# Projecting the keys and values of two head groups in one 256-column product, one group ahead

**Profile.** One profiled execution on the slowest core, in us unless ns is written; L12 is line 12 of the kernel. 1 busy time (PEld: TensorE's weight loads), 2 busy tenths in 40 slices (PEclk: granted clock), 3 DMA queues, 4 the chain that ended last, 5 costly groups with the idle time before them and its releaser, 6 DMA issues. The chain is left out here.

```text
span 747.8 us, 15441 instructions
## 1 busy us (share of the span) xinstructions
PE 664.9 (89%) x4772; PEld 607.8 (81%) x4773; DVE 584.4 (78%) x1345; ACT 547.4 (73%) x1920; POOL 466.6 (62%) x636
## 2 busy tenths in 40 slices
PE   1877999999999999999999999999987639999994
PEld 0767899899889989988998999899976528888883
DVE  7588888798878888887888888777677688777771
ACT  4876888788877888888887888788876235666651
POOL 4676677677677667776776677677654223644533
PEclk9989999999999999999999999999999859999998
DMA  6100100010010001001010101000079151333222
GB/s 202 57 0 29 57 1 29 23 36 30 1 57 1 29 1 58 2 30 57 1 30 1 57 2 40 27 32 1 1 252 339 61 166 36 48 51 57 43 43 28
DMA packets 36327, 37.75 MB, mean 50 GB/s; under 512 B 2752, under 2 KB 31168, under 8 KB 36256
## 3 DMA queue, kind: packets, MB, share of 16 engines
q1 hardware_dynamic: 31840, 30.84, 12.6%
q0 software_dynamic: 4416, 6.03, 5.0%
HBM read 31.62 MB, written 5.24 MB: 49 GB/s over the span
## 5 line engine op out<-in xcount | busy, mean ns | idle before, releaser
L1122 POOL TENSOR_SCALAR shared<-shared,rsum 128x256 f32<-128x256 f32 x256 | 175.5, 696 | 40.3 <-DVE rsum L783 34.7
L560 ACT ACTIVATE shared<-s,nmax 128x256 f32<-128x256 f32 x256 | 120.7, 487 | 5.0 <-DVE nmax L778 5.0
L574 ACT ACTIVATE shared<-route_bank,head_w 128x512 f32<-128x512 f32 (+1 forms) x124 | 80.6, 682 | 43.5 <-PE route_bank L347 43.5
L788 DVE TENSOR_TENSOR pt_lo<-t,pt_hi 128x512 fp32r<-128x512 f32 x128 | 87.5, 684 | 24.6 <-ACT pt_hi L566 24.6
L1137 POOL TENSOR_SCALAR cq<-y 128x512 fp32r<-128x512 f16 x64 | 39.7, 620 | 106.8 <-DVE y L799 106.8
L566 ACT CAST pt_hi<-t 128x512 fp32r<-128x512 f32 x128 | 75.0, 586 | 38.6 <-PE t L335 38.5
L335 PE MATMUL t<-ident,shared 128*128 128x128 f32 x512 | 80.4, 280 | 19.7 <-DVE pt_lo L788 13.6
L1116 POOL TENSOR_TENSOR rstd<-rstd,half 128x6 f32<-128x6 f32 x64 | 86.8, 1357 | 5.3
L335 PEld LDWEIGHTS t<-ident,shared 128*128 128x128 f32 x512 | 58.5, 142 | 33.7 <-POOL shared L1122 25.0
L778 DVE TENSOR_REDUCE nmax<-s 128x2 f32<-128x512 f32 x128 | 84.4, 681 | 0.0
L751 DVE TENSOR_TENSOR start<-pj_a,rstd 128x512 f32<-128x512 f32 x61 | 42.2, 691 | 49.4 <-POOL rstd L1116 48.4
(11 more groups left out here) (244 smaller groups left out, 1919.5 us busy)
## 6 DMA issues: line engine op xcount, KB each, us to landing
expert_w<-in_w SPq DMA_DIRECT2D x24, 512.0 KB, 9.4
spare<-in_wT SPq DMA_DIRECT2D x16, 256.0 KB, 2.9
wp_raw<-in_wpT SPq DMA_DIRECT2D x16, 256.0 KB, 2.8
spare<-in_wT SPq DMA_DIRECT2D x16, 128.0 KB, 3.2
spare<-in_wkvT SPq DMA_DIRECT2D x16, 128.0 KB, 3.2
spare<-in_x SPq DMA_DIRECT2D x1, 1024.0 KB, 5.3
x_hat<-acc SPq DMA_DIRECT2D x1, 1024.0 KB, 4.5
out<-spare SPq DMA_DIRECT2D x1, 1024.0 KB, 7.9
```

The source lines that it names most:

```text
L560: e = act.activation(probs[:, st, h * S:(h + 1) * S], s_bank[st][:, h * S:(h + 1) * S], ACT.Exp, bias=nmax[:, st, h:h + 1], accum_out=psum ...
L574: m = act.activation(qk[:, at + c0:at + c0 + n], src[:, c0:c0 + n], ACT.Identity, scale=head_w[:, 2 * w:2 * w + 1], bias=head_w[:, 2 * w + ...
L788: dve.tensor_tensor(pt_lo[:, :, c], pt_bank[:].rearrange("p (n s) -> p n s", n=4), pt_hi[:, :, c].bitcast(F32), ALU.subtract).then_inc(ptl ...
L1122: m = pool.tensor_scalar(probs[:, st, c], probs[:, st, c], rsum[:, st, h:h + 1], 1.0, ALU.mult, ALU.mult)
```

**Starting point.**

| | before |
|---|---|
| time, median of 3 runs | 751.92 us (748.57 to 752.47) |
| time of the profiled execution | 749.63 us |
| its span | 747.8 us |
| mean granted TensorE clock | 0.971 of full speed |
| TensorE (PE) busy | 664.9 us, 89% of the span |
| VectorE (DVE) busy | 584.4 us, 78% |
| ScalarE (ACT) busy | 547.4 us, 73% |
| GpSimd (POOL) busy | 466.6 us, 62% |

**Task.**

```python
ln_out = _ln(hidden_states, ln_w, ln_b)
q  = _ln(_fp8_linear_pertensor(ln_out, wq,  wq_scale,  q_in_scale).reshape(b, s, g, hpg, d), qln_w, qln_b)
k  = _ln(_fp8_linear_pertensor(ln_out, wk,  wk_scale,  k_in_scale).reshape(b, s, g, d), kln_w, kln_b)
v  =     _fp8_linear_pertensor(ln_out, wv,  wv_scale,  v_in_scale).reshape(b, s, g, d)
core = _gqa(q, k, v).reshape(b, s, nh * d)              # self attention
qx = _ln(_fp8_linear_pertensor(ln_out, wqx, wqx_scale, qx_in_scale).reshape(b, s, g, hpg, d), qxln_w, qxln_b)
kx, vx = split(einsum('bsi,oi->bso', cond, w_kv_x))     # kx is layer-normed like k
xout = _gqa(qx, kx, vx).reshape(b, s, nh * d)           # attention to the context
out = fp8(concat([core, xout])) @ wproj                 # then x + tanh(g) * out, then the experts
# batch 4, 256 rows each, hidden 256, 8 groups of 2 query heads, head size 128, 8 experts, top 2
```

**Change tried.** The 256-column product takes one input and two adjacent weight blocks. In groups 0, 2, 4 and 6 the input of the keys (type 2) meets the key blocks of the next group and of the own group; in groups 1, 3, 5 and 7 the input of the values (type 3) meets the value blocks of the own group and of the next one (group 7 has no next, so its product has 128 columns). So 8 matmuls of 128 columns per row tile become 4 of 256. The values of group 0 have no earlier group: `project_v0` makes them in the start, by 32 matmuls of 128 columns, with weights loaded and split apart. Keys made ahead wait in `k_next`, values made ahead in a third column block of `v_hi` and `v_lo`. The squares, the roots and the scaling follow: three normed heads in even groups, one in odd ones, instead of two. To make room, the parts of keys and of context queries lose their second buffer, the separate buffer of the quantised rows (`y16`) becomes the rows' own (`y_bf`), and the row of zeros loses its own. The order of the operations inside `step` changes on all four engines, and the loop of SyncE's loads is unrolled.

```diff
+        def pair_of(v):
+            even = v // B % 2 == 0
+            return even, 0 if even else 2 * D, 2 * D if even else 0, (2 if v // B + 1 < G else 1) * D
...
             def project_kv(v, par, b, st, to=pj_b, free=None):
...
-                for typ, c0, o0 in ((2, 4 * D, 0), (3, 7 * D, 3 * D)):
-                    for i, (k, part) in enumerate(((0, 0), (0, 1), (1, 0), (1, 1))):
-                        pe.matmul(to[:, o0:o0 + D], xq[:, typ, k, t0:t0 + P],
-                                  w_ring[:, par, part, k, c0:c0 + D], start=i == 0, stop=i == 3)
+                even, o0, o1, n = pair_of(v)
+                for i, (k, part) in enumerate(((0, 0), (0, 1), (1, 0), (1, 1))):
+                    pe.matmul(to[:, o0:o0 + n], xq[:, 2 if even else 3, k, t0:t0 + P],
+                              w_ring[:, par, part, k, 4 * D + o0:4 * D + o0 + n], start=i == 0, stop=i == 3)
...
+            def project_v0(to, half):
+                for j in range(B):
+                    t0 = (B * half + j) * P
+                    for i, (k, part) in enumerate(((0, 0), (0, 1), (1, 0), (1, 1))):
+                        m = pe.matmul(to[:, j * D:(j + 1) * D], xq[:, 3, k, t0:t0 + P], v0_w[:, part, k, :], start=i == 0, stop=i == 3)
+                m.then_inc(v0_done, 1)
...
             pe.wait_ge(xq_y, 20)
+            pe.wait_ge(v0_ready, 1)
+            project_v0(pt_bank, 0)
+            pe.wait_ge(v0_split, 1)
             turn_probs(0, 0, 0)
...
             turn_heads(1, 1, 0)
+            pe.wait_ge(exp_done, 4)
+            project_v0(s_bank[1], 1)
             turn_heads(1, 1, 1)
...
                 if above(u, 1):
                     out_project(g2, p2, b2, u - 2, 1)
+                if below(u + 1):
+                    turn_heads(u + 1, bh, 1)
                 if above(u, 0):
                     values(u - 1, b1, 1)
                 turn_probs(u, 0, 0)
-                if below(u + 1):
-                    turn_heads(u + 1, bh, 1)
                 scores(u, b, 1, 0)
                 scores(u, b, 1, 1)
-                turn_probs(u, 0, 1)
                 if below(u + 2):
                     project_q(u + 2, pv, bv, 1)
+                turn_probs(u, 0, 1)
+                if below(u + 1):
+                    turn_heads(u + 1, bh, 2)
+                if below(u + 2):
                     project_kv(u + 2, pv, bv, 1)
                 values(u, b, 0)
                 if above(u, 0):
                     out_project(g1, p1, b1, u - 1, 0)
-                if below(u + 1):
-                    turn_heads(u + 1, bh, 2)
...
             def square_kv(v, b, st, src=pj_b):
-                for j in range(2):
+                even, _, _, n = pair_of(v)
+                for j in range(3 if even else 1):
...
-                act.copy(v_hi[:, b, st, :], src[:, 2 * D:4 * D]).then_inc(stats_ready, 1)
+                first, vs = (3 * D, D) if even else (D, D + n)
+                act.copy(v_hi[:, b, st, 0:vs], src[:, first:first + vs]).then_inc(stats_ready, 1)
...
             def normalise_kv(v, b, st, src=pj_b):
-                dve.tensor_tensor(qn[:, b % 2, st, 4 * D:6 * D].rearrange("p (n d) -> p n d", d=D),
-                                  src[:, 0:2 * D].rearrange("p (n d) -> p n d", d=D),
-                                  head_bc(rstd[:, st, 4:6], 2), ALU.mult)
-                dve.tensor_tensor(v_lo[:, b, st, :], src[:, 2 * D:4 * D], v_hi[:, b, st, :].bitcast(F32),
+                even, _, _, n = pair_of(v)
+                if even:
+                    dve.tensor_scalar(k_next[:, b, st, :], src[:, 0:D], rstd[:, st, 4:5], None, ALU.mult)
+                    dve.tensor_tensor(qn[:, b % 2, st, 4 * D:6 * D].rearrange("p (n d) -> p n d", d=D),
+                                      src[:, D:3 * D].rearrange("p (n d) -> p n d", d=D),
+                                      head_bc(rstd[:, st, 5:7], 2), ALU.mult)
+                else:
+                    dve.tensor_scalar(qn[:, b % 2, st, 5 * D:6 * D], src[:, 0:D], rstd[:, st, 4:5], None, ALU.mult)
+                first, vs = (3 * D, D) if even else (D, D + n)
+                dve.tensor_tensor(v_lo[:, b, st, 0:vs], src[:, first:first + vs], v_hi[:, b, st, 0:vs].bitcast(F32),
                                   ALU.subtract).then_inc(normkv_done, 1)
...
             def smooth(g, u, a):
...
-                    act.wait_ge(clip_done, n - 1)
+                    act.wait_ge(cq_done, n - 1)
...
             def step(g, par, b):            # VectorE; its `prepare` makes the weights of later groups
                 u = 4 * g + b
                 bv, bh = (b + 2) % B, (b + 1) % B
-                prepare(g, b, 0)
+                prepare(g, par, b, 0)
+                if below(u + 1):
+                    normalise_q(u + 1, bh, 1)
+                row_max(u, 0, 0)
+                if above(u, 0):
+                    probs_lo(u - 1, 1, 0)
+                if below(u + 1):
+                    normalise_kv(u + 1, bh, 1)
+                row_sum(u, 0, 0)
+                row_max(u, 0, 1)
+                split_heads(u, b, 2)
                 if above(u, 0):
                     quantise(u - 1, 0)
-                if below(u + 1):
-                    normalise_q(u + 1, bh, 1)
-                if above(u, 0):
-                    probs_lo(u - 1, 1, 0)
-                if above(u, 0):
-                    row_max(u, 0, 0)
-                if below(u + 1):
-                    normalise_kv(u + 1, bh, 1)
-                if above(u, 0):
-                    row_max(u, 0, 1)
-                if above(u, 0):
                     probs_lo(u - 1, 1, 1)
-                if above(u, 0):
-                    row_sum(u, 0, 0)
-                split_heads(u, b, 2)
...
```

More of the change, by code:

```diff
@@ L80, in attention @@
         QN = 2 * ST * NC_C * D
-        start = sb("start", [P, QN + NC_C * D // 2])
+        start = sb("start", [P, QN + (NC_C + 1) * D // 2])
         w_raw = spare[:].rearrange("p (k c) -> p k c", k=KT)
@@ L97, in attention @@
         ctx_raw = shared[:, 0:KT * T].rearrange("p (k t) -> p k t", k=KT)
[L98 to L101, removed]
+        qk_hi = sb("qk_hi", [P, 4 * HC], F32R)
+        qk_lo = sb("qk_lo", [P, 4 * HC], F32R)
+        k_next = sb("k_next", [P, B, ST, D])
+        v_hi = sb("v_hi", [P, B, ST, 3 * D], F32R)
+        v_lo = sb("v_lo", [P, B, ST, 3 * D], F32R)
         nmax = sb("nmax", [P, 2, 2])
@@ L108, in attention @@
         y_bf = sb("y_bf", [P, 2, 2 * S], BF16)
-        y16 = sb("y16", [P, 2, 2 * S], F16)
+        in_home = start[:, QN - NC_C * D:QN - NC_C * D + 2 * S].bitcast(BF16).rearrange("p (a c) -> p a c", a=2)
         cq = sb("cq", [P, 2, 2, 2 * S], F32R)
+        no_row = y_bf[:, 0, :].bitcast(F32)
+        v0_raw = shared[:, KT * T:KT * T + KT * D].rearrange("p (k d) -> p k d", k=KT)
+        v0_w = cq[:, 1, 0, :].rearrange("p (n k d) -> p n k d", n=2, k=KT)
         gate = sb("gate", [P, 4])
@@ L179, in input_part, with width, loaded_w, later_blocks @@
             i = m - 8
-            h = (y_bf, y16)[i % 2][:, i // 2 % 2, :]
-            return 17 + i, h.bitcast(BF16), h.bitcast(F16), xq[:, i % 4, i // 4:i // 4 + 1, t]
+            h = (y_bf, in_home)[i % 2][:, i // 2 % 2, :]
+            return 17 + i, h, h.bitcast(F16), xq[:, i % 4, i // 4:i // 4 + 1, t]
+        def width(g):
+            return (8 if g + 1 < G else 7) * D
+        def loaded_w(g):
+            return 16 * (6 * ((g + 2) // 2) + 5 * ((g + 1) // 2))
+        def later_blocks(g):
+            return (4, 5, 6) if g % 2 == 0 else (4, 6, 7) if g + 1 < G else (4, 6)
+        def home_of(b, i):
+            return ((b % 2) * HC, 2 * HC, 3 * HC)[i]
+        def pair_of(v):
+            even = v // B % 2 == 0
+            return even, 0 if even else 2 * D, 2 * D if even else 0, (2 if v // B + 1 < G else 1) * D
         def above(value, least):
@@ L210, in load_w @@
             def load_w(g):
[L211 to L215, removed]
+                both = ((0, wq_v, g * 2 * D, 2), (2, wq_v, g * 2 * D + 2 * G * D, 2))
+                if g % 2 == 0:
+                    own = ((4, wq_v, (g + 1) * D + 4 * G * D, 1), (5, wq_v, g * D + 4 * G * D, 1),
+                           (6, wkv_v, g * D, 1), (7, wkv_v, g * D + G * D, 1))
+                else:
+                    own = ((4, wkv_v, g * D, 1), (5, wkv_v, g * D + G * D, 1),
+                           (6, wq_v, g * D + 5 * G * D, 2 if g + 1 < G else 1))
+                for blk, src, at, n in both + own:
+                    sp.dma_start(w_raw[:, :, blk * D:(blk + n) * D], src[:, :, at:at + n * D]).then_inc(w_loaded, 16)
             def load_wp(g):
@@ L237, in _ @@
             load_x(2)
+            sp.dma_start(v0_raw, wq_v[:, :, 5 * G * D:5 * G * D + D]).then_inc(v0_loaded, 16)
             load_ctx(2)
             load_wp(0)
-            with sp.Fori(1, G) as g:
+            for g in range(1, G):
                 sp.wait_ge(w_ready, g)
-                sp.sem_inc(sync_gate, 1)
                 load_w(g)
                 sp.wait_ge(wp_ready, g)
```

(108 more changed lines are left out.)

103 lines of the change are left out of this document (57 added, 46 removed).

**Predicted.** The prediction took TensorE to set the pace in the units, busy 67.38 of 70 us, but not in the start. It summed 751.9 - 18.5 (products) + 4 (start) - 2 (balance) = 735 us, range 720 to 749.

**After the run.** Change in run time: -4.5%.

| | before | after |
|---|---|---|
| time, median | 751.23 us (748.57 to 752.47, 4 runs) | 716.86 us (715.48 to 719.06, 4 runs) |
| ratio to before | | 0.9553 (95% interval 0.9529 to 0.9577) |
| span of the profiled execution | 747.8 us | 717.3 us |
| TensorE busy, matmuls | 664.9 us, 4772 | 644.7 us, 4548 |
| TensorE idle (span less busy) | 82.9 us | 72.6 us |

The account below looks back on a forecast made before the run.

Parts of the forecast that it names:

- the other engines' higher load: In the units, VectorE's share rising from 0.84 to about 0.88, with a little more scaling, so some waits grow.
- the balance: In the units, shorter waits for probabilities' remainder (11.6 us) and scaled heads (7.7 us) against growing waits: 2 us gain.
- The product: In each row tile, four 256-column matmuls replace eight of 128, saving 0.33 us; 18.5 us over 56 row tiles.
- The start: From 40 to 60 us, not bound by TensorE; first values add weight split, copy and subtraction it awaits: 4 us cost.
- the 32 matmuls of the first values: Added matmuls costing 3.4 us, cancelling the 3.4 us that group 7 saves by dropping half of its matmuls.
- The way to the other side: In 30 units, new order and single buffers add a 1.3 us TensorE wait each: 39 us more, 774 us; slower 0.10.

**Why the prediction was wrong in size.**

The direction was right, faster, but 735 us was forecast (720 to 749) and 716.9 measured.

**Main cause.** The larger part of the gain is the order of the operations, on all four engines at once. The kernel before, with its own products and buffers and only the changed order on TensorE, ScalarE, VectorE and GpSimd, took 726.4 us against 749.9: 23.5 us. The 256-column product gives 15.7 us (in the changed kernel, cut back into two products of 128 columns, 732.6 against 716.9), and what the change needs besides costs 6.2 us (732.6 - 726.4). The three are steps between four measured times, 749.9, 726.4, 732.6 and 716.9 us, so they add up by construction. With TensorE's old list the product and its needs were worth about as much together: with the other three orders changed in the kernel before it took 750.9 us (752.3 before), and the changed kernel with TensorE's old list 737.2 (749.9 before), 11.3 us counted from each one's kernel before. With the new list it is 10.9 counted so (23.5 and 34.4 us of gain). The kernel before itself differed by up to 2.4 us from one set of runs to another.

**The step that failed: the order was booked at 2 us.** The prediction took TensorE's 67.38 busy of 70 us as work, and had 11.6 and 7.7 us of its waits, for the probabilities' remainder and for the scaled heads, that a new order should shorten. It let the other engines' higher load eat almost all of that and booked 2 us as the balance; the order was worth 23.5. With 23.5 in the place of 2 the forecast's own sum gives 751.9 - 18.5 + 4 - 23.5 = 713.9 us. The load ate little of it: from 130 to 480 us VectorE was busy for 291.55 us before and for 327.18 with the full change, and TensorE's idle time fell from 13.8 to 2.7 us all the same. And there was more to gain than the list of waits showed, because a matmul's modelled end covers part of a wait behind it. The kernel before, matmuls and then the weight load:

```profile
308.56 0.28 PE L323 MATMUL s<-qk_hi,qk_lo 128*128 128x256 f32 x1
309.23 0.63 PE L335 MATMUL t<-ident,shared 128*128 128x128 f32 x4 [0.39 <-DVE pt_lo L788]
```

```profile
309.19 0.42 PEld L335 LDWEIGHTS t<-ident,shared 128*128 128x128 f32 x4 [0.56 <-POOL shared L1122]
```

The turn of the probabilities starts 0.67 us after the last score, where scores follow each other at 0.12 us; 0.55 us are lost, 0.39 are booked as idle, and the weight load shows 0.56. From 60 to 500 us the weight loads waited 30.7 us before and 6.0 us with all four orders changed, 24.7 us less; the matmuls' own list had only 20.1 us to lose (11.6, 7.7 and 0.8). The weight loads' waits that are left with all four orders, from 60 to 500 us:

```profile
PEld route_bank L347 <- DVE start L749: 4.7, 15, 2.3
PEld t L335 <- issue: 0.5, 2, 0.3
PEld s L323 <- ACT shared L560: 0.4, 1, 0.4
PEld pj_a L289 <- DVE start L749: 0.4, 1, 0.4
```

In the starts of TensorE's matmuls the gain stands where the waits were: in units 8 to 25 the scores and what TensorE waits for behind them, up to the start of its next work, took 3.94 us of a unit before and 3.08 with all four orders, 0.86 of the 0.95 us by which a unit became shorter.

From 130 to 480 us TensorE was busy for 336.21 us before, 96%, and for 350.00 us with all four orders changed. A unit took 16.8 us before, 15.9 us with all four orders and 15.5 us with the full change, by the scaling of the query heads, which comes twice a unit (344.6 us over 41 distances, 341.2 over 43, 347.7 over 45). So at 96% busy TensorE still had 0.9 us of a unit to give. These lines are the kernel before, with all four orders, and the full change:

```profile
L751 DVE TENSOR_TENSOR start<-pj_a,rstd x42: 691/691/692, 131.6 to 476.2; 128x512 f32<-128x512 f32 x42
```

```profile
L749 DVE TENSOR_TENSOR start<-pj_a,rstd x44: 669/691/693, 134.8 to 476.0; 128x512 f32<-128x512 f32 x44
```

```profile
L810 DVE TENSOR_TENSOR start<-pj_a,rstd x46: 668/692/694, 130.5 to 478.2; 128x512 f32<-128x512 f32 x46
```

**How the order acts.** Each engine works through a fixed list, and one unit's chain runs through all four: scores, maximum, exponentials, sums, scaled probabilities, their turn, their two parts, values, quantised rows. Before, TensorE asked for the second turn of the probabilities right after the scores, with nothing between to cover the other engines' work. GpSimd stood for 67.4 of 350 us in front of the widening of the quantised rows, with the next scaling and the next root of the norm behind it; with all four orders changed it stood there for 34.1. Its timeline before, and with all four orders changed:

```profile
312.15 0.62 POOL L1137 TENSOR_SCALAR cq<-y 128x512 fp32r<-128x512 f16 x1 [3.37 <-DVE y L799]
312.75 1.54 POOL L1122 TENSOR_SCALAR shared<-shared,rsum 128x256 f32<-128x256 f32 x2
314.37 0.20 POOL L1114 TENSOR_SCALAR rstd<-ssq 128x6 f32<-128x6 f32 x1
```

```profile
312.79 0.62 POOL L1124 TENSOR_SCALAR cq<-y 128x512 fp32r<-128x512 f16 x1 [2.59 <-DVE y L797]
313.38 0.94 POOL L1109 TENSOR_SCALAR shared<-shared,rsum 128x256 f32<-128x256 f32 x2
```

The wait at the widening did not by itself make the scaling behind it late in these lines: before, VectorE began the inverse sums that this scaling needs (`rsum`) only at 311.98 us and took 0.16 us for them, so the widening put it back by 0.6 us.

No engine's order does it alone. In the kernel before, TensorE's new order alone took 752.5 us (749.9 before): the wait for the remainder vanished, and TensorE waited instead for the scaled heads, 10.8 us in 350. The other three alone took 750.9 (752.3 before): there the wait for the remainder stayed, 15.9 us. With only GpSimd's list left old it took 771.1 (752.3 before): GpSimd stood at the widening for 100.1 of 350 us, and TensorE's weight loads waited 10.8 us for its scaling and 20.3 us for the heads that VectorE scales with its roots. With only ScalarE's left old it took 759.7 (752.3 before). In the changed kernel TensorE's old order costs 20.3 us. That the lists must fit is thus shown for three engines; no run leaves VectorE's old alone. How the 23.5 us divide among single moves within the lists was not tried.

**The product: the price right, the gain a little less.** Forecast: four matmuls of 256 columns in 0.52 us for eight of 128 in 0.85, 0.33 us less, and 18.5 us for the 56 row tiles of seven groups. In the 36 row tiles of the steps of units 8 to 25 the four take 0.56 us on average and the eight took 0.89, 0.33 us less as forecast. The time fell by 15.7 us, 0.28 us for a row tile: part of what the pair gives back is waited away, and from the start of the query product to the next turn of the probabilities it is 1.08 us with the pair and 1.00 us with 128-column products, in the changed kernel both. That a matmul's cost hardly depends on its columns holds from 128 to 256 only; the six of 512 columns that begin at 304.98 us in the kernel before cost 0.23 us each.

The eight of 128 columns cost 0.106 us each in the row tile that the forecast used (0.85 / 8). The Trainium skill, page "TensorE: Matmul & The Clock Gate", section "LDWEIGHTS (loading the stationary operand)", gives a weight load about P / 1.2 ns for P columns, an estimate of 107 ns for 128. The trace's 0.106 us agrees with it.

**The start, right in sum.** Forecast: 4 us for waits and 3.4 us for the 32 matmuls of the first values, with 3.4 us given back by group 7, which drops half of its matmuls. With 128-column products the changed kernel reaches the first row maxima of unit 1 7.3 us later than the kernel before with all four orders, and regains 3.1 us from unit 26 to unit 30, where group 7 is projected. Between, it falls back by another 3 us, a cost that the forecast had only inside its balance of 2 us; the uneven heads and the single buffers lie there, and it was not divided further. Of all this 6.2 us remain in the time.

**The way to the other side did not come.** The prediction named an extra wait of 1.3 us in each unit, from the single buffers for the keys and the context's queries and the new order. With the change TensorE's idle time from 130 to 480 us fell from 13.8 to 2.7 us.

**What to carry to other kernels.**

Where four engines run fixed lists with waits across them, a change of order is one change over all lists: TensorE's part alone lost 0.4%, the other three without it gained 0.2%, all parts but GpSimd's lost 2.4% and all but ScalarE's 0.9%, and the whole was worth 3.2%. Before calling an engine bound by its own work, read the distance of its instructions' starts and the waits of the weight loads, not the busy share alone; and where such a wait has two reasons, look which of them ended last. An operation that waits long in an in-order list is judged by what stands behind it: with its old list among three new ones GpSimd stood 100.1 of 350 us at the quantised rows, TensorE waited for the scaling and the roots behind them, and the kernel was 2.4% slower than before.

**What the hardware showed that was not expected.**

GpSimd's scaling of the probabilities became faster without being touched: 710 ns for one before, 583 with all four orders changed, 580 with the full change (130 to 480 us). VectorE's subtraction for the heads became slower, 736, 823 and 832 ns. A pair of scalings takes 0.93 or 1.87 us, and the difference goes with what VectorE does beside it. The kernel before, GpSimd and then VectorE:

```profile
300.92 0.93 POOL L1122 TENSOR_SCALAR shared<-shared,rsum 128x256 f32<-128x256 f32 x2
...
304.19 1.87 POOL L1122 TENSOR_SCALAR shared<-shared,rsum 128x256 f32<-128x256 f32 x2
```

```profile
300.88 0.68 DVE L778 TENSOR_REDUCE nmax<-s 128x2 f32<-128x512 f32 x1
301.48 0.41 DVE L758 TENSOR_TENSOR start<-pj_b,rstd 128x256 f32<-128x256 f32 x1
...
304.00 1.32 DVE L773 TENSOR_TENSOR qk_lo<-shared,qk_hi 128x512 fp32r<-128x512 f32 x2
```

The slow pair ran beside subtractions with both inputs in SBUF, the fast one beside operations that read a PSUM bank. From 130 to 480 us of the kernel before, the 84 scalings that ran mostly beside operations reading a PSUM bank took 477 to 484 ns each, and the 47 that ran mostly beside subtractions with both inputs in SBUF (`qk_lo` and `w_ring`) 899 to 1427 ns; with all four orders changed only 23 of 177 ran beside such subtractions. The Trainium skill, page "SBUF — State Buffer", section "SBUF: two separate sides", says that a VectorE operation with two SBUF inputs and a GpSimd operation that reads SBUF exclude each other at a pair of ports that they share. The trace agrees in direction, 1.87 against 0.93 us. How much of the order's gain came this way was not isolated.
